# A graph-attention kernel: the last graph's output products and turned tiles in spare PSUM banks, its contexts joint, and two reorderings

### What is the reference?

```python
# 16 graphs, 512 nodes, 256 features, f32
h = relu(adj @ (x @ W1) + b1)
h = relu(adj @ (h @ W2) + b2)
x = layernorm(x + adj @ (h @ W3) + b3)
q, k, v = x @ Wq.T + bq, x @ Wk.T + bk, x @ Wv.T + bv      # 8 heads of 32
attn = softmax((q @ k.T) * 32**-0.5 * (adj + adj))         # per head, 512 x 512
ctx = attn @ v
out = layernorm(x + ctx @ Wo.T + bo)
```

### What does the change do?

- Two job banks serve as a third and fourth bank for turned tiles in the last graph, and one job bank holds the output products of all "late" parts: the last two parts of graph 14 and all of graph 15.
- The last graph's steps are joined in pairs, except the last two.
- In the last graph VectorE also copies slots 6, 14, 22 and 30.
- Late output products come two slots later (15 for 13), and so does the norm of late joint parts (17 for 15).
- In every graph the norm of a joint part (normalise2) stands behind the two masks of its pair, no longer ahead of them; on VectorE the single division comes before the single residual.
- In every graph SyncE issues the q stack of head group 1 ahead of the stores of the graph before, and the two first stores behind both stacks.

```diff
-JOINT, SINGLE = ((0, 2), (2, 2), (4, 2), (6, 2)), tuple((step, 1) for step in range(8))
+JOINT, LAST = ((0, 2), (2, 2), (4, 2), (6, 2)), ((0, 2), (2, 2), (4, 2), (6, 1), (7, 1))
...
-RINV_LAG, CTX_LAG, WO_LAG = 7, 11, 13
-
-PV_LAGS, Y2_LAGS, NORM2_LAGS = (9, 11), (13, 15), (15, 17)
+JOINTLY, LATE, SINGLY = range(3)
+RINV_LAGS, PV_LAGS, CTX_LAGS = (7, 7, 7), (9, 9, 11), (11, 11, 11)
+WO_LAGS, Y2_LAGS, NORM2_LAGS = (13, 15, 15), (13, 15, 15), (15, 17, 17)
...
+        spare_banks = free_banks
+        spare_from = {k: ended[holder[k]] for k in spare_banks}
...
-            return slot % GROUP == 0
+            return slot % GROUP == 0 or g == B - 1 and slot % (2 * GROUP) == 6
...
+        def kind_of(part):
+            if part.size == 1:
+                return SINGLY
+            return LATE if part.n >= part_of[B - 2, NT].n else JOINTLY
...
+        def in_context_bank(part):
+            return kind_of(part) == JOINTLY
+
         def bank_before(part):
-            joint = part.size == 2 or part.n and parts[part.n - 1].size == 2
-            return part.outputs if joint else part.outputs - 1
+            return sum(q.first >= NT and in_context_bank(q) for q in parts[:part.n])
 
         def output_of(part, k):
-            return ctx_ps[:, F * k:F * (k + 1)] if part.size == 2 else ctx_ps[:, 2 * P:2 * P + F]
+            half = (part.first + k) % 2
+            bank = ctx_ps if in_context_bank(part) else job_ps[spare_banks[0]]
+            return bank[:, F * half:F * (half + 1)]
+
+        def turn_bank(graph, k):
+            if graph == B - 1 and k % 4 >= 2:
+                return job_ps[spare_banks[k % 4 - 1]]
+            return turn_ps[k % 2]
...
             def iteration(b):
                 if b > 0:
                     load_mask(b - 1, NT - 1)
-                store((b, -1), 0)
                 if b < B - 1:
                     stack_group(b - 1, 1, "k")
+                    stack_group(b - 1, 1, "q")
+                store((b, -1), 0)
+                store((b, -1), 1)
                 copy_v(b - 1)
-                store((b, -1), 1)
                 store((b, -1), 2)
-                if b < B - 1:
-                    stack_group(b - 1, 1, "q")
                 store((b, -1), 3)
...
-                if (last := g * SLOTS + k - 2) >= 0:
+                banks = 4 if g == B - 1 and k >= 2 else 2
+                if banks == 4 and k < 4:
+                    pe.wait_ge(job_done, spare_from[spare_banks[k - 1]])
+                elif (last := g * SLOTS + k - banks) >= 0:
...
                     copy_reciprocals(single_made)
+                    normalise_context(single_made)
                     residual2(single)
-                    normalise_context(single_made)
                     moments2(single)
                     copy_turned(b, first)
                     variance2(single)
-                    normalise2(b, second)
+                    normalise2(output_at(b, second, NORM2_LAGS, (SINGLY,)))
                     mask_scores(b, first)
                     mask_scores(b, second)
                     reciprocals(b, second)
                     widen_reciprocals(b, second)
+                    normalise2(normed)
                     copy_reciprocals(made)
                     residual2(joint)
                     normalise_context(made)
```

More of the change, by code:

```diff
@@ L350, in by_vector @@
         def by_vector(g, slot):
-            return slot % GROUP == 0
+            return slot % GROUP == 0 or g == B - 1 and slot % (2 * GROUP) == 6
         parts, part_of = [], {}
         for g in range(B):
-            for start, size in SINGLE if g == B - 1 else JOINT:
+            for start, size in LAST if g == B - 1 else JOINT:
                 part = Part(len(parts), g, start, size, sum(q.first >= NT for q in parts))
@@ L361, in gcn_attention_kernel, with part_at, output_at @@
                     part_of[g, step] = part
-        def part_at(b, i, joint_lag, single_lag):
-            for size, lag in ((2, joint_lag), (1, single_lag)):
-                if lag is None or (i - lag) % GROUP:
+        def kind_of(part):
+            if part.size == 1:
+                return SINGLY
+            return LATE if part.n >= part_of[B - 2, NT].n else JOINTLY
+        def part_at(b, i, lags, kinds=(JOINTLY, LATE, SINGLY)):
+            for kind in kinds:
+                if (i - lags[kind]) % GROUP:
                     continue
-                (graph, off), k = ago(b, i, lag)
+                (graph, off), k = ago(b, i, lags[kind])
                 part = part_of.get((graph + off, k // GROUP))
-                if part is not None and part.size == size and part.first + size - 1 == k // GROUP:
+                if part is not None and kind_of(part) == kind and part.first + part.size - 1 == k // GROUP:
                     return part
             return None
-        def output_at(b, i, joint_lag, single_lag):
-            part = part_at(b, i, joint_lag, single_lag)
+        def output_at(b, i, lags, kinds=(JOINTLY, LATE, SINGLY)):
+            part = part_at(b, i, lags, kinds)
             return part if part is not None and part.first >= NT else None
@@ L704, in turn @@
                 for c in range(NT):
-                    last = pe.transpose(turn_ps[k % 2][:, c * P:(c + 1) * P],
+                    last = pe.transpose(turn_bank(g, k)[:, c * P:(c + 1) * P],
                                         probs[:, ring, c * P:(c + 1) * P], ident[:])
@@ L743, in out_product @@
             def out_product(b, i):
-                part = output_at(b, i, WO_LAG, WO_LAG)
+                part = output_at(b, i, WO_LAGS)
                 if part is None:
@@ L750, in out_product @@
                     pe.wait_ge(y2_ready, part.outputs)
+                if not in_context_bank(part):
+                    pe.wait_ge(job_done, spare_from[spare_banks[0]])
                 if b == 0:
@@ L760, in iteration @@
                     first, second = 2 * p, 2 * p + 1
-                    joint, single = part_at(b, second, PV_LAGS[0], None), part_at(b, second, None, PV_LAGS[1])
+                    joint, single = part_at(b, second, PV_LAGS, (JOINTLY, LATE)), part_at(b, second, PV_LAGS, (SINGLY,))
                     context(single)
@@ L802, in copy_turned @@
                     act.wait_ge(pv_made, n)
-                act.activation(probsT[:, turned_place(g, k), :], turn_ps[k % 2][:], ACT.Copy).then_inc(copied_act, 1)
+                act.activation(probsT[:, turned_place(g, k), :], turn_bank(g, k)[:], ACT.Copy).then_inc(copied_act, 1)
             def exponentials(b, i):
@@ L934, in copy_turned @@
                     dve.wait_ge(pv_made, n)
-                dve.tensor_copy(probsT[:, turned_place(g, k), :], turn_ps[k % 2][:]).then_inc(copied_dve, 1)
+                dve.tensor_copy(probsT[:, turned_place(g, k), :], turn_bank(g, k)[:]).then_inc(copied_dve, 1)
             def reciprocals(b, i):
-                part = part_at(b, i, RINV_LAG, RINV_LAG)
+                part = part_at(b, i, RINV_LAGS)
                 if part is None:
@@ L961, in copy_reciprocals @@
                 dve.wait_ge(pv_made, part.n + 1)
-                if part.outputs:
-                    dve.wait_ge(wo_made, part.outputs)
+                if (n := bank_before(part)):
+                    dve.wait_ge(wo_made, n)
                 n = part.size * P
@@ L972, in normalise_context @@
                 dve.wait_ge(rinvT_ready, part.n + 1)
-                joint = part.size == 2 or part.n and parts[part.n - 1].size == 2
-                if (n := part.n if joint else part.n - 1) > 0:
-                    dve.wait_ge(ctx_split, n)
+                if part.n:
+                    dve.wait_ge(ctx_split, part.n)
                 a = part.first % 2
@@ L991, in residual2 @@
                         dve.wait_ge(out_stored[t + k], 16 * part.graph)
-                made = ctx_ps[:] if part.size == 2 else output_of(part, 0)
+                bank = ctx_ps if in_context_bank(part) else job_ps[spare_banks[0]]
+                made = bank[:] if part.size == 2 else output_of(part, 0)
                 dve.tensor_tensor(y2[:, t:t + part.size, :], made.rearrange("p (k f) -> p k f", f=F),
@@ L1008, in variance2, with normalise2 @@
                     dve.bn_aggr(mv2[:, t % 2, :], stats2[:, t % 2, :]).then_inc(mv2_ready, 1)
-            def normalise2(b, i):
-                part = output_at(b, i, *NORM2_LAGS)
+            def normalise2(part):
                 if part is None:
@@ L1095, in iteration @@
                     outs = [(graph, j - OUT3) for graph, j in jobs_in(b, p) if OUT3 <= j < X_T]
-                    made, single_made = part_at(b, second, CTX_LAG, None), part_at(b, second, None, CTX_LAG)
-                    joint, single = output_at(b, second, Y2_LAGS[0], None), output_at(b, second, None, Y2_LAGS[1])
+                    made = part_at(b, second, CTX_LAGS, (JOINTLY, LATE))
+                    joint = output_at(b, second, Y2_LAGS, (JOINTLY, LATE))
```

(11 more changed lines are left out.)

### Where does the old version spend its time?

One profiled execution on the slowest core, in us unless ns is written; L12 is line 12 of the kernel. 1 busy time (PEld: TensorE's weight loads), 2 busy tenths in 40 slices (PEclk: granted clock), 3 DMA queues, 4 the chain that ended last, 5 costly groups with the idle time before them and its releaser, 6 DMA issues.

```text
span 1167.1 us, 30093 instructions
## 1 busy us (share of the span) xinstructions
PE 1139.1 (98%) x10881; PEld 1009.6 (87%) x10881; DVE 898.6 (77%) x2370; ACT 778.3 (67%) x1764; POOL 396.4 (34%) x982
## 2 busy tenths in 40 slices
PE   8899999999999999999999999999999999999976
PEld 7778898988989898898988989898898988888865
DVE  4667796887868788796877968788796877968776
ACT  4257666677766767666677766767666677766865
POOL 4223252432424233251432424233252432423233
PEclk9999999999999999999999999999999999999989
DMA  7292668475476746668476476746557576466840
GB/s 218 35 174 47 133 90 154 78 108 128 80 145 97 126 97 94 131 85 154 82 101 135 79 143 99 136 85 98 130 83 154 85 106 129 79 87 101 127 83 20
DMA packets 84914, 125.81 MB, mean 108 GB/s; under 512 B 7320, under 2 KB 36128, under 8 KB 84768
## 3 DMA queue, kind: packets, MB, share of 16 engines
q1 hardware_dynamic: 84768, 123.90, 60.5%
HBM read 44.18 MB, written 8.39 MB: 45 GB/s over the span
## 4 chain that ended last, share of the span: by engine, by line
PE 83%; DMA 8%; DVE 4%; SPq 2%; ACT 1%; issue 1%; POOL 1%; POOLq 0%; DVEq 0%; ACTq 0%
PE job L562 35%; PE turn L705 15%; PE ctx_ps L730 9%; PE score L687 9%; PE job L638 8%; DMA q_stack<-q_l 7%; PE ctx_ps L562 4%; PE ctx_ps L740 2%; SPq L480 2%; PE job L617 1%; DVE stats L1070 1%; ACT probs L818 1%; DVE y L1016 1%; DVE hids_l L1030 1%; DMA adj_in<-in_adj 0%
## 5 line engine op out<-in xcount | busy, mean ns | idle before, releaser
L818 ACT ACTIVATE probs<-probs,shift 128x512 f32<-128x512 f32 x512 | 366.2, 718 | 37.7 <-POOL shift L1156 36.8
L923 DVE CUSTOM_DVE_ANT_0 probs<-score,mask 128x512 f32<-128x512 f32 x512 | 331.7, 686 | 65.2 <-PE score L687 65.2
L803 ACT ACTIVATE probsT<-turn 128x512 f32<-128x512 f32 x384 | 226.2, 589 | 139.0 <-PE turn L705 138.7
L1156 POOL TENSOR_SCALAR shift<-rowmax 128x1 f32<-128x1 f32 x512 | 110.9, 217 | 604.1 <-DVE rowmax L923 602.1
L705 PE MATMUL turn<-ident,probs 128*128 128x128 f32 x2048 | 268.1, 273 | 4.3 <-ACT probsT L803 4.1
L705 PEld LDWEIGHTS turn<-ident,probs 128*128 128x128 f32 x2048 | 234.8, 141 | 24.2 <-ACT probs L818 6.0
L687 PE MATMUL score<-k_stack,q_stack 128*128 128x512 f32 x496 | 176.0, 435 | 4.0 <-DMA q_stack<-q_l 2.0
L844 ACT ACTIVATE prod_h<-job 128x512 fp32r<-128x512 f32 x96 | 57.4, 598 | 108.1 <-PE job L638 62.9
L730 PE MATMUL ctx_ps<-probsT,v_use 128*32 128x128 f32 x4096 | 126.8, 275 | 0.9 <-DVE y L993 0.9
L730 PEld LDWEIGHTS ctx_ps<-probsT,v_use 128*32 128x32 f32 x4096 | 108.4, 110 | 21.7 <-issue 16.3
L1054 DVE TENSOR_TENSOR prod_l<-job,prod_h 128x512 fp32r<-128x512 f32 x96 | 66.4, 692 | 77.4 <-ACT prod_h L844 75.8
(11 more groups left out here) (126 smaller groups left out, 2502.6 us busy)
## 6 DMA issues: line engine op xcount, KB each, us to landing
mask<-in_adj SPq DMA_DIRECT2D x64, 256.0 KB, 4.3
k_stack<-k_h SPq DMA_DIRECT2D x62, 256.0 KB, 5.6
k_stack<-k_l SPq DMA_DIRECT2D x62, 256.0 KB, 8.3
adj_in<-in_adj SPq DMA_DIRECT2D x15, 1024.0 KB, 10.2
q_stack<-q_h SPq DMA_DIRECT2D x60, 256.0 KB, 9.8
q_stack<-q_l SPq DMA_DIRECT2D x60, 256.0 KB, 10.7
x_in<-in_x SPq DMA_DIRECT2D x16, 512.0 KB, 7.8
out<-y SPq DMA_DIRECT2D x64, 128.0 KB, 2.1
```

The costliest lines, as they stand in the source:

```text
L803: act.activation(probsT[:, turned_place(g, k), :], turn_ps[k % 2][:], ACT.Copy).then_inc(copied_act, 1)
L818: act.activation(ring, ring, ACT.Exp, bias=shift[:, k % 8:k % 8 + 1], scale=SCORE_SCALE, accum_out=rowsum[:, step // 2 % 2, column:column ...
L923: dve.tensor_tensor_reduce(probs[:, soft(b, i), :], score_ps[i % 2][:], mask[:, t, :], 1.0, float(np.finfo(np.float32).min), ALU.mult, ALU ...
L1156: pool.tensor_scalar(shift[:, h:h + 1], rowmax[:, h:h + 1], -SCORE_SCALE, None, ALU.mult).then_inc(shift_ready, 1)
```

### How fast was the old version?

| what | value |
|---|---|
| median of three runs | 1167.9 us |
| profiled execution, its own time / span in the profile | 1169.12 / 1167.1 us |
| busy: TensorE, VectorE, ScalarE, GpSimd | 1139.1 (98%), 898.6 (77%), 778.3 (67%), 396.4 us (34%) |
| 400 to 900 us: busy TensorE, VectorE, ScalarE | 499.11, 394.32, 345.25 of 500 us |
| 900 to 1060 us: busy TensorE | 159.71 of 160 us |
| exponential (L818), ACT copy of a turned tile (L803) | 718 ns, 589 ns |
| masking (L923), DVE copy of a turned tile (L935) | 686 ns, 683 ns |
| two joint output products (L562) of the last iteration's first pairs | 1105.17 and 1119.43 us |
| first score from adjT (slot 16 of the last graph) | 1133.38 us |
| last instruction of VectorE | starts 1164.45 us |

### What did the forecast say?

TensorE was taken to set the time until about 1100 us, with the change paying in the last graph. Gains of 5 + 1.3 + 1.2 + 0.8, less 0.8, made 7.5 us: 1160.4 us, range 1156.5 to 1164.5.

### What happened to the run time?

Run time stayed within half a per cent, down by 0.22%.

The changed kernel takes 1164.62 us (median of 20 runs, 1162.52 to 1167.61) against 1167.91 us before (median of 20 runs, 1166.32 to 1168.75): ratio 0.9978, 95% interval 0.9971 to 0.9984, 3.3 us faster. The profiled execution took 1163.79 us with a span of 1162.0 us, 5.1 us less than the span of before. The traces differ by more than the medians, since the profiled execution of before took 1.2 us more than its median and that of after 0.8 us less.

The account below looks back on a forecast made before the run.

Parts of the forecast that it names:

- this mechanism: Last graph: output products wait for GpSimd's split because they come in the very next pair, and block scores behind them.
- all 4.7 us of the waits of before: Last graph: joint output products wait for GpSimd's split, 4.7 us in four waits, the second leading into granted clock 0.76.
- return little: Every graph: the reorderings free VectorE and the queue, not TensorE; only one stack wait of 1.2 us near the end.
- The stack waits: Near the end, before the last graph: the one q stack wait of 1.2 us, entered in the sum as 0.8 us.
- 5 us for its first half: Last graph, 1107 to 1133 us: 5 us back, out of at most 6.3.
- 1.3 for its second: Last graph's single steps: about 4.45 us each instead of 4.77, over four steps 1.3 us less.
- The 6.3 us: Last graph, 1107 to 1133 us: VectorE needs 19.7 of 26 us with two more copies, so at most 6.3 come back.
- 1.2 us shorter: Drain: last context starts about 1 us earlier, and the division ahead of the residual gives 0.4; counted as 1.2 us.
- its way to slower: Last pairs: joint parts and later outputs pile up on VectorE and lengthen the drain, 1171 us; slower by over 0.2%: 0.04.
- the forecast 7.5: Whole kernel: net saving of 7.5 us, from 8.3 us of gains less some 0.8 us.
- 0.8 us had been set aside: Whole sum: some 0.8 us subtracted for new waits of joined parts.

Follow-up runs that it names:

- the first four experiments: Changed kernel with: norm ahead of masks except last graph, 1161.3 us; GpSimd's additions one pair earlier, 1161.21; steps 4, 5 single, 1162.71; old queue order, 1196.26.

### Why was the prediction wrong, and what held?

The prediction was 1160.4 us with a range of 1156.5 to 1164.5; 1164.62 us was measured. The direction was right, the size was off by more than a factor of two.

**The main cause of the gain: the later output products of the last graph.** In the kernel with GpSimd's additions moved one pair earlier (1161.21 us, 6.7 us under before), putting the products alone back by two slots, into the pair right behind the division, makes 1166.63 us of it: 5.4 us. TensorE then waits 7.2 us in five waits for GpSimd's split, where the kernel with later products waits once, 3.1 us. By the traces 2.2 us of this lie among the scores and 3.4 in the drain. Taking the two extra banks for turned tiles away costs the same kernel 1.7 us.

The prediction had this mechanism, but counted two waits too many among the scores. It put all 4.7 us of the waits of before among the scores; only the first two of the four, 2.0 us, lie there, the other two in the drain. And it let the second of them lead into the half clock. Before, TensorE waited 1.44 us up to 1119.43 us and the clock fell to 1.2 GHz for 6.8 us from 1120.0 us on; ScalarE then idled 4.89 us. The score of slot 8, ahead of this, starts 1.94 us earlier after the change, that of slot 10 8.84 us. The later products are only part of that jump: with them alone put back, the wait of that pair is there again (1.11 us up to 1115.55 us), yet the clock stays full until 1148.7 us and slot 10 still starts 8.60 us earlier than before, slot 8 3.57. What the bank of their own, the joint contexts and the two more copies on VectorE give was not run alone, and what lets the clock fall is not shown.

**The main cause of the shortfall, and the step that failed: "return little" for the reordering on VectorE.** The prediction held that the norm behind the masks frees VectorE in the steady graphs, that TensorE sets the time there, and that nothing is lost. That missed that the norm moves into the time in which GpSimd adds the bias to two tiles of the residual. While the additions run, a norm of 128x256 takes 0.83 us instead of 0.41 (17 of the 64 do; where two follow each other they take 1.58 us instead of 0.70), and an addition up to 0.89 us instead of 0.73. VectorE comes late to hids_l, the low half of the hidden features, two pairs on, and TensorE waits for it 3.6 us in 13 waits between 100 and 1060 us. With the norm put back ahead of the masks up to the last graph the kernel takes 1161.3 us; with the norm left in place and GpSimd's additions one pair earlier it takes 1161.21 us. Both agree: the overlap costs 3.3 to 3.4 us. With it the times spread from 1162.5 to 1167.6 us in 20 runs, without it from 1161.0 to 1161.6 in ten. The Trainium skill, page "SBUF — State Buffer", section "Who interferes with whom", says that VectorE and GpSimd share one pair of SBUF ports, that a tensor_scalar in a two-port mode holds it for its whole length, and that whichever comes second blocks fully. The trace agrees in the order: 16 of the 17 slow norms began after the addition beside them, and all 17 ended 0.15 us after it. It does not show that they stood still until then, as a norm alone takes 0.41 us and not 0.15; the longest one (0.94 us) began 0.06 us ahead of its addition. That the norm ran in a two-port mode, no record here shows.

**The stack waits were taken for the gain of the queue's reordering (0.8 us).** The 1.2 us wait in graph 14 is indeed gone. At slot 14 of that graph the changed kernel is 1.73 us behind before, at slot 16 0.35 us and at slot 18 0.80 us: a gain of 0.9 us. But the worth of the reordering is another. With the old order on the queue put back alone the kernel takes 1196.26 us, since TensorE waits 27.5 us in 13 waits for the q stack: the later norm holds the store, and the store holds the stack. The prediction had judged the two reorderings one by one.

**The last graph's slots were mis-sized downwards.** 5 us for its first half and 1.3 for its second were forecast. From its first score to that of slot 16 it gained 7.6 us (from 0.79 us behind before to 6.83 us ahead); from slot 16 to slot 30 it gained only 0.3 (to 7.11 ahead). The 6.3 us taken as the most that VectorE's busy time from 1107 to 1133 us allows were no bound: work can leave a fixed window, and the half starts ahead of it. Which pieces left it was not traced. In the second half ScalarE was eased (busy 4.05 of 4.77 us in one step, 4.52 before), but VectorE is now busy 4.74 of the same 4.77 us, and from 1127 to 1144.65 us TensorE is busy 17.01 of 17.65.

**The drain had the wrong sign.** 1.2 us shorter was forecast, it became 2.0 us longer (16.1 us from the score of slot 30 to the end before, 18.1 after). Context 7 does start before the output product of step 6, as said. But steps 4 and 5 share one residual. Before, these two residuals started at 1150.61 and 1155.62 us; the joint one starts at 1150.78 us, though the last scores come 7.1 us earlier. Its statistics, its 1.16 us of waiting for the reciprocal root and its norm stand ahead of the division of step 7, and TensorE waits 3.1 us for what follows from that division. With these two steps single the kernel takes 1162.71 us and the drain 17.3 us, so this explains 0.8 of the 2.0 us; the rest stays open. The prediction had named this pile-up as its way to slower, but gave it no term in the sum beyond 0.8 us.

**The sum.** By the traces the change gave 5.1 us of the forecast 7.5, and the 2.4 us between them are these: 1.6 ahead of the last graph (0.8 us late instead of 0.8 early, from the overlap) and 3.2 in the drain (2.0 lost for 1.2 gained) are missing, 1.6 us more came from the slots of the last graph (7.9 for 6.3), and 0.8 us had been set aside: 1.6 + 3.2 - 1.6 - 0.8 = 2.4. The medians differ by 3.3 us only, since the traced execution of before took 1.2 us more than its median and that of after 0.8 us less; the overlap, worth 2.1 and 2.7 us in the traces of the two kernels without it, is worth 3.3 to 3.4 us in the medians. Without the overlap the time, 1161.2 us, would have been 0.8 us from the forecast, but by luck: the error in the drain and the one in the slots had opposite signs.

### What carries over to other kernels?

Moving an operation on an engine with time to spare isn't free: look at what GpSimd does at the new place, as two operations that take 0.41 and 0.73 us apart can hold each other up, and do it for every graph of the loop. An order on one engine and an order on a DMA queue that waits for it are one change; judge them together. A jump in one pair is not the price of one edit: put each edit back alone before it gets the credit. Joining tiles saves time per tile (a joint residual took 0.69 us, a single one 0.42) and can cost it in the drain, where the chain from the last input to the last output counts and its first links should be done early.

### What did the runs show of the hardware?

- A norm (tensor_scalar, SBUF to SBUF, 128x256) beside a GpSimd addition of the same size took 0.83 us, at most 0.94, for 0.41, and ended 0.15 us after the addition in all 17 cases; VectorE's addition that read one operand from PSUM took 0.41 us beside the same addition.
- The kernel before has two levels of time: nine executions measured beside the first four experiments took 1166.3 to 1166.7 us (spans of 1164.5 to 1164.6 us, mean granted clock 0.999) or 1167.8 to 1168.8 us (spans of 1165.8 to 1166.9 us, clock 0.996 to 0.997). The profiled one (clock 0.996) had the stretch of 6.8 us at half clock in the last graph, which by itself makes 6.8 / 2 / 1167.1 = 0.003 of clock. If the slower level is that of the executions with such a stretch, it costs 1.2 to 2.4 us; the other executions have no trace to show it. The Trainium skill, page "TensorE: Matmul & The Clock Gate", section "What's actually happening", has TensorE at either 1.2 or 2.4 GHz and nothing between; the stretches of these traces agree, all at full or half.
